# New orders on all engines, products of ones in TensorE's waits, a mask row read with stride zero, and two small terms of the layer norms moved to VectorE

## The chip, the cores and the metric

The kernel runs on one core of one Trainium2 chip. The metric is the device time of one execution in microseconds (us), and lower is better. A difference under about 1% cannot be told from no change for this kernel.

## The reference, cut to what matters

The input `x` has 4 batches of 512 tokens with 128 channels. Four blocks each add their result to `x`, and each takes the layer norm (mean removed, divided by the root of variance + 1e-5) of the `x` that the block before it left:

```python
x = x + L0_xattn(layernorm(x), ctx)        # one head, 32 keys per batch: softmax(q k / sqrt(128)) v, plus its own input, times Wo
x = x + L0_ffn(layernorm(x))               # 8 experts, the best one per token: gelu(x W1[e] + b1[e]) W2[e] + b2[e], times its gate
x = x + L1_xattn(layernorm(x), ctx, mask)  # 16 heads of 8 channels, 32 keys; score = where(mask, -1e30, score)
x = x + L1_ffn(layernorm(x))               # 16 experts of 96, the best 4 of 2 groups per token, plus one shared expert
# L1_ffn: sum over experts of combine[n, e] * (silu(x w1[e]) * (x w3[e])) w2[e]
```

All of it is float32. A token of one batch never needs another batch, apart from the sorting of tokens by expert in `L0_ffn`.

## The kernel before, in words

Each engine has a list of stages written out by hand, `ORDER`, with entries such as `pick:2` (stage and number), and it executes that list strictly from left to right. An engine that comes to a stage whose semaphore is not up waits there, and everything behind it in the list waits too. `BANKS` gives the users of each of the eight PSUM banks in order. `take` (L1174) makes TensorE wait until the user before in the same bank has been read out. The lists were made together, so a new order of one engine goes with new orders of the others and new banks.

Batches have the numbers 0 to 3, and the sorted tokens go in two groups: group 0 is batch 0, and group 1 is batches 1 to 3 (`GROUPS`). The stages that the change and the prediction touch are these:

- **Layer norms.** `statistics` (L867, VectorE) takes four BATCH_NORM_STATS and four BATCH_NORM_AGGREGATE into `mv` (mean and variance). It runs in `moments:b` (norm 1), `add:b` (norm 2, after x gets the first block's result), `comb:b` (norm 3) and `addx:b` (norm 4). `rstd_of` (L775, GpSimd, stages `rstd1` to `rstd4`) forms `ve` = variance + eps and `nm` = -mean, then `rstd` by a power, then `shift_of` = nm * rstd. The normalising itself is `vn` on VectorE for the three (norm, batch) pairs in `NORM_DVE`, and `an1` to `an4` on ScalarE for the rest.
- **First attention and routing.** `turn`, `score`, `shift`, `exp`, `soft`, `wturn`, `wcopy`, `own` and `mix` make the first attention of a batch. `pick:b` (VectorE, L938) chooses the expert of each token, and `lts`, `pexp`, `prob` make its gate. `rank:g` (TensorE) and `start:g` (VectorE) count the tokens and give each its row (`slot0`). `table:g` gives the expert of each tile of 128 rows.
- **Sorting.** `scatter:t` (GpSimd, one indirect DMA for each of 16 token tiles) writes the normalised tokens in sorted order to DRAM. SyncE's queue then loads expert weights and sorted tokens in one written order: for group 1 the weights of eight tiles, which wait for earlier tiles to be done, then a wait for all twelve scatters, then the first four pairs of tiles. `xt`, `xtc`, `th`, `tgelu`, `ty` and `yb` work a pair of tiles, `store` writes it back, and `fetch:t` (GpSimd, 16 indirect DMAs) brings a token tile back. `comb:b` adds it to x.
- **Second attention.** Stages `turn3`, `q`, `sc` (scores of one batch in four banks, begun with a product of ones and the mask row), then for each of four parts `max`, `shf`, `exp1`, `sum`, `inv`, `an`, `at`, `acopy`, `av`, and `addx`.
- **Second feed-forward.** `turn4`, `lg` (router logits), `hi4`, `lo4` (splitting in two float32r parts), then 13 blocks per batch of `gu` (six products of 512 columns), `silu`, `up`, `gm`, `snd`. The router is `ra`, `rb`, `rg`, `rt`, `rw` on VectorE, then `gt`, `gtc`, `e`, `ec`. `rgu` and `lgu` split the weights `gu1` once, ahead of all that.

## Time and profile before

| | |
|---|---|
| median of 3 runs | 278.08 us (275.36 to 278.18) |
| the profiled execution's own time | 276.97 us |
| its span, first to last instruction | 275.2 us |
| TensorE busy | 245.0 us (89%), mean granted clock 0.932 of full |
| VectorE, GpSimd, ScalarE busy | 177.2, 162.4, 141.6 us |

TensorE is busy for most of the span, but a busy share is a mean over stages with different limits. Up to about 112 us the work runs in a chain through all engines and the DMA queues. From there on TensorE has nearly always something to do. The granted clock tells at which of its two levels, 1.2 or 2.4 GHz (0.5 and 1.0), TensorE's array ran.

### The profile page before, as it was taken

Reading aid. Unit: us, or ns where it says so; the run is one execution under the profiler, and the core shown is the slowest. Engines: PE = TensorE matmul, PEld = TensorE weight load, DVE = VectorE, ACT = ScalarE, POOL = GpSimd, SP = SyncE. Lnnn points to the kernel's source line nnn. Section 1 sums busy time; section 2 is a strip of 40 time slices with the busy share of each in tenths; the row PEclk is TensorE's granted clock in tenths of the full one; section 3 lists DMA queues with packets and bytes.
Section 4 is the critical chain, followed back from the end, with each engine's and each line's share of the span. In section 5 each row is a group of like instructions: output and inputs, shape, how many; then the busy total and the mean of one; then the engine's idle time right before and its main releaser. Section 6 shows DMA issues by size and latency. Waiting matters only on the chain.

```text
span 275.2 us, 5255 instructions
## 1 busy us (share of the span) xinstructions
PE 245.0 (89%) x1714; PEld 212.9 (77%) x1714; DVE 177.2 (64%) x614; ACT 141.6 (51%) x280; POOL 162.4 (59%) x185
## 2 busy tenths in 40 slices
PE   8799778693779699799969999999999999999996
PEld 8698567583666698576858999888897888868995
DVE  1949799651495946686999689874395556934211
ACT  2486544496224994547667857854612447423200
POOL 0799783775860231577968886289351946007690
PEclk9979755997599999799998999999999999999999
DMA  6993830657419522111000001000000010000011
GB/s 196 389 377 150 261 86 15 179 167 209 114 24 304 152 61 58 30 48 29 23 0 2 1 2 38 2 2 0 0 2 0 0 40 0 1 2 0 0 40 38
DMA packets 19770, 20.96 MB, mean 76 GB/s; under 512 B 1936, under 2 KB 17696, under 8 KB 19488
## 3 DMA queue, kind: packets, MB, share of 16 engines
q1 hardware_dynamic: 14272, 15.88, 18.1%
q10 hardware_dynamic: 4448, 2.66, 3.3%
q0 software_dynamic: 1024, 2.10, 2.5%
q8 instruction: 14, 0.23, 0.3%
q14 instruction: 12, 0.10, 0.1%
HBM read 14.60 MB, written 6.03 MB: 75 GB/s over the span
## 4 chain that ended last, share of the span: by engine, by line
PE 57%; DVE 23%; issue 7%; DMA 6%; ACT 3%; POOL 2%; SPq 1%; POOLq 0%; ACTq 0%; DVEq 0%
PE bank L1158 51%; DVE x L1037 4%; PE bank L1356 3%; DVE st L870 3%; PE bank L1191 2%; DMA rows<-in_rows 2%; DMA xn<-sorted_y,slot 2%; PE bank L1312 1%; DMA sorted_y<-ys 1%; ACT hT L698 1%; DVE mv L873 1%; SPq L604 1%; DVE lr L942 1%; DMA xs<-sorted_x 1%; DVE ys L1027 1%
## 5 line engine op out<-in xcount | busy, mean ns | idle before, releaser
L850 POOL TENSOR_TENSOR hm<-act,gx 128x512 f32<-128x512 f32 x48 | 60.3, 1289 | 36.3 <-PE bank L1158 22.1
L757 ACT ACTIVATE act<-bank 128x512 f32<-128x512 f32 (+1 forms) x52 | 30.7, 596 | 44.8 <-PE bank L1158 33.4
L1130 DVE TENSOR_TENSOR act<-act,bank 128x512 f32<-128x512 f32 x48 | 31.6, 681 | 32.4 <-ACT act L757 32.2
L1158 PE MATMUL bank<-w,hm 128*128 128x128 f32 x384 | 45.6, 275 | 0.0
L1158 PE MATMUL bank<-xTh,gu1h 128*128 128x512 f32 (+1 forms) x104 | 43.9, 422 | 1.8 <-POOL xTl L843 1.7
L1158 PEld LDWEIGHTS bank<-w,hm 128*128 128x128 f32 x384 | 44.5, 192 | 0.8 <-issue 0.5
L1158 PE MATMUL bank<-xTl,gu1h 128*128 128x512 f32 (+1 forms) x104 | 41.9, 403 | 0.0
L1158 PE MATMUL bank<-xTh,gu1l 128*128 128x512 f32 (+1 forms) x104 | 41.4, 399 | 0.0
L837 POOL TENSOR_TENSOR an<-at,rz 128x512 f32<-128x512 f32 x16 | 16.7, 1048 | 25.0 <-DVE rz L1061 21.6
L698 ACT ACTIVATE hT<-bank,w 128x128 f32<-128x128 f32 x60 | 17.9, 367 | 24.8 <-PE bank L1158 19.8
L1158 PEld LDWEIGHTS bank<-xTh,gu1h 128*128 128x128 f32 (+1 forms) x104 | 19.8, 191 | 7.7 <-issue 2.9
L639 ACT ACTIVATE xn<-x,shift_of,rstd 128x128 f32<-128x128 f32 x52 | 21.4, 483 | 6.4 <-POOL shift_of L785 6.4
L1158 PE MATMUL bank<-V,aT 128*128 128x128 f32 (+1 forms) x160 | 24.1, 303 | 0.0
L1158 PEld LDWEIGHTS bank<-xTh,gu1l 128*128 128x128 f32 (+1 forms) x104 | 19.7, 190 | 5.1
L1158 PEld LDWEIGHTS bank<-V,aT 128*128 128x128 f32 (+1 forms) x160 | 21.8, 209 | 1.6 <-ACT aT L683 0.6
L1158 PEld LDWEIGHTS bank<-xTl,gu1h 128*128 128x128 f32 (+1 forms) x104 | 19.8, 190 | 4.2 <-issue 0.2
L1158 PE MATMUL bank<-xsT,w 128*128 128x128 f32 x120 | 19.6, 311 | 2.2 <-DVE xsT L1021 1.5
L805 POOL DMA_INDIRECT sorted_x<-xn,slot x16 | 16.0, 999 | 8.5 <-DVE slot L998 3.6
L830 POOL DMA_INDIRECT xn<-sorted_y,slot x16 | 15.5, 966 | 8.9 <-issue 4.5
L1158 PE MATMUL bank<-w,hT 128*128 x120 | 17.3, 290 | 3.6 <-ACT hT L698 3.6
L1158 PEld LDWEIGHTS bank<-xsT,w 128*128 128x128 f32 x120 | 17.5, 221 | 3.1 <-issue 2.1
L1158 PEld LDWEIGHTS bank<-w,hT 128*128 128x128 f32 x120 | 15.4, 201 | 5.1 <-issue 4.9
(184 smaller groups left out, 433.8 us busy)
## 6 DMA issues: line engine op xcount, KB each, us to landing
w<-in_w SPq DMA_DIRECT2D x30, 193.0 KB, 3.2
xs<-sorted_x SPq DMA_DIRECT2D x14, 128.0 KB, 2.8
sorted_y<-ys ACTq DMA_DIRECT2D x14, 128.0 KB, 3.0
wf<-in_gu SPq DMA_DIRECT2D x1, 1632.0 KB, 12.5
sorted_x<-zeros SPq DMA_DIRECT2D x1, 1216.0 KB, 15.1
x<-in_x SPq DMA_DIRECT2D x4, 256.0 KB, 6.2
w<-in_w SPq DMA_DIRECT2D x1, 1024.0 KB, 9.3
w<-in_w SPq DMA_DIRECT2D x1, 768.0 KB, 15.4
```

The lines of the kernel that those rows point to most:

```text
L639: nc.scalar.activation(normal(k, b)[:, j, :], x[:, b * TPB + j, :], ACT.Identity, bias=shift_of[:, ln(k, b), j:j + 1], scale=rstd[:, ln(k, ...
L698: last = nc.scalar.activation(hT0[:, n % 4, k, :], cut(bank[bank_of("th", n)], k), ACT.Gelu, bias=b1_tile[:, n % SLOTS0, k:k + 1])
L757: nc.scalar.activation(act[0:m, n % RING, :], bank[bank_of("g", n)][0:m, :], ACT.Silu).then_inc(s.silu_ready, 1)
L805: nc.gpsimd.indirect_dma_start(xs_dram[g][:, :], bass.IndirectOffsetOnAxis(ap=slot0[:, n:n + 1], axis=0), xn2[:, n, :], None).then_inc(s.s ...
L830: nc.gpsimd.indirect_dma_start(xn2[:, n, :], None, ys_dram[g][:, :], bass.IndirectOffsetOnAxis(ap=slot0[:, n:n + 1], axis=0))\
L837: nc.gpsimd.tensor_tensor(an1[:, n % 2, :, :], at1[:, n % 2, :, :], over(rz1[:, n % 2, :], KV), ALU.mult).then_inc(s.an1_ready, 1)
L850: nc.gpsimd.tensor_tensor(hm[:, n % RING, :], act[:, n % RING, :], gx[:, n // N1 % 2, :], ALU.mult).then_inc(s.hm_pool, 1)
L870: last = nc.vector.bn_stats(st[:, own, j, :], xc[:, j, :])
L1037: nc.vector.scalar_tensor_tensor(x[:, t, :], xn2[:, t, :], score0[:, t:t + 1], x[:, t, :], ALU.mult, ALU.add).then_inc(s.x2_ready, 1)
L1130: nc.vector.tensor_tensor(dst[0:m, c % RING, :], act[0:m, c % RING, :], bank[bank_of("u", c)][0:m, :], ALU.mult).then_inc(s.up_ready, 1)
L1158: return nc.tensor.matmul(dst, lhsT, rhs, start=start, stop=stop, skip_group_check=True)
L1356: last = nc.tensor.transpose(into[:, j, :], flat(an1[:, c % 2, QH * j:QH * j + QH, :]), ident)
```

## The change

The four engine orders and the banks are all replaced. The same stages are in them, with two exceptions: GpSimd's list has one `mask` in place of four, and TensorE's list has 27 new stages `fill`, each of which multiplies ones by ones twice, 512 columns wide, into a bank that nobody reads. Eight fills stand ahead of `v1:2`, one each ahead of `xt:4` and `ty:4`, eleven between `ty:5` and `regs:5`, two between `regs:5` and `xt:6`, and two on either side of `turn4:0`.

`nm` and `ve` are formed by VectorE at the end of `statistics` (13 and 16 of them). The first step of `pick` takes two instructions in place of four. `maskrow` keeps 32 columns per batch, and TensorE reads it with stride zero for the 16 heads. The file also gets stages and tensors (`w2h`, `high`, `low`, `oT`, `addt`, ...) for a split second product, which only entries of `SPLIT` and `GX_PSUM` would use; both sets are empty and no order names those stages.

```diff
 # TensorE (the new order up to the second feed-forward; then two of the later lines)
+        "warm:64 kv:0 kv:1 fold:0 value:0 wT:0 fill:39 fill:0 route:0 kv:2 wr:0 turn:0 turn:1 vr:0 score:0 own:0 own:1 "
+        "score:1 wturn:0 turn:2 turn:3 mix:0 mix:1 score:2 wturn:1 own:2 own:3 score:3 rank:0 mix:2 mix:3 own:4 own:5 own:6 "
+        "fill:33 own:7 kv:3 regs:0 regs:1 wturn:2 fill:16 fill:17 mix:4 mix:5 fill:12 wturn:3 mix:6 mix:7 fill:32 v1:0 v1:1 "
+        "fill:36 v1:2 xt:0 rank:1 xt:1 th:0 xt:2 xt:3 th:1 regs:2 th:2 ty:0 th:3 th:4 th:5 ty:1 th:6 th:7 ty:2 regs:3 regs:4 "
+        "fill:5 xt:4 v1:3 th:8 th:9 ty:3 xt:5 th:10 fill:11 ty:4 ty:5 fill:3 fill:29 fill:1 fill:15 fill:28 fill:24 fill:13 "
+        "fill:30 fill:10 fill:26 fill:35 regs:5 fill:27 fill:31 xt:6 th:11 xt:7 th:12 xt:8 th:13 ty:6 xt:9 th:14 th:15 th:16 "
+        "ty:7 ty:8 turn3:0 th:17 th:18 q:0 ty:9 sc:0 xt:10 th:19 th:20 ty:10 xt:11 th:21 xt:12 th:22 th:23 th:24 ty:11 xt:13 "
+        "at:0 at:1 th:25 ty:12 xt:14 th:26 av:0 th:27 xt:15 av:1 at:2 th:28 at:3 av:2 av:3 th:29 ty:13 ty:14 ty:15 fill:14 "
+        "fill:22 turn4:0 fill:37 fill:34 lg:0 gu:0 gu:1 gu:2 gu:3 gu:4 gu:5 gt:0 snd:0 gu:6 gu:7 gu:8 turn3:1 e:0 gu:9 gu:10 "
+        "q:1 snd:1 turn3:2 sc:1 snd:2 snd:3 snd:4 snd:5 gu:11 q:2 at:4 snd:6 sc:2 snd:7 snd:8 at:5 av:4 snd:9 at:6 av:5 "
...
+        "gu:46 snd:36 gt:3 snd:37 e:3 gu:47 gu:48 gu:49 gu:50 gu:51 snd:38 snd:39 snd:40 snd:41 snd:42 snd:43 snd:44 snd:45 "
 # ScalarE
-        "bq1:0 bf:0 kv:0 kv:1 fold:0 unturn:0 an1:1 exp:0 an1:2 wcopy:0 unturn:1 unturn:2 an1:3 rgu:0 rgu:1 rgu:2 rgu:3 "
+        "bq1:0 bf:0 kv:0 kv:1 fold:0 an1:1 kv:2 unturn:0 an1:2 unturn:1 an1:3 exp:0 rgu:0 rgu:1 rgu:2 rgu:3 rgu:4 rgu:5 "
+        "rgu:6 wcopy:0 exp:1 unturn:2 rgu:7 wcopy:1 unturn:3 exp:2 an2:0 kv:3 exp:3 wcopy:2 wcopy:3 an2:1 tgelu:0 an2:2 "
+        "tgelu:1 tgelu:2 tgelu:3 store:0 tgelu:4 tgelu:5 tgelu:6 store:1 pexp:0 pexp:1 store:2 pexp:2 pexp:3 tgelu:7 an2:3 "
 # GpSimd
-        "rstd2:2 rstd2:3 scatter:8 scatter:9 scatter:10 scatter:11 scatter:12 scatter:13 scatter:14 scatter:15 kblk:2 vblk:2 "
-        "fetch:0 fetch:1 fetch:2 fetch:3 vblk:3 lgu:5 lgu:6 lgu:7 rstd3:0 kblk:3 an:0 an:1 an:2 an:3 rstd4:0 lo4:0 fetch:4 "
+        "rstd1:0 wnorm:0 rstd1:1 rstd1:2 mask:0 kblk:0 rstd1:3 kblk:1 kblk:2 kblk:3 lgu:0 lgu:1 lgu:2 lgu:3 lgu:4 lgu:5 "
+        "lgu:6 lgu:7 rstd2:0 scatter:0 scatter:1 scatter:2 scatter:3 vblk:0 vblk:1 rstd2:1 vblk:2 vblk:3 rstd2:2 scatter:4 "
+        "scatter:5 scatter:6 rstd2:3 scatter:7 scatter:8 scatter:9 scatter:10 scatter:11 scatter:12 scatter:13 scatter:14 "
+        "scatter:15 fetch:0 fetch:1 fetch:2 fetch:3 rstd3:0 an:0 an:1 an:2 an:3 rstd4:0 lo4:0 fetch:4 fetch:5 fetch:6 "
+        "fetch:7 fetch:8 fetch:9 fetch:10 fetch:11 rstd3:1 fetch:12 fetch:13 fetch:14 rstd3:2 gm:1 gm:2 gm:3 gm:4 gm:5 gm:6 "
 # VectorE
-        "bo16:0 soft:0 vr:0 pick:0 add:0 start:0 table:0 shift:1 shift:2 shift:3 soft:1 lts:0 soft:2 soft:3 add:1 pick:1 "
-        "pick:2 pick:3 prob:0 xtc:0 start:1 xtc:1 table:1 add:2 add:3 yb:0 xtc:2 yb:1 xtc:3 lts:1 lts:2 lts:3 v1:0 yb:2 "
+        "bias:0 moments:0 wnorm:0 wred:0 moments:1 wscale:0 moments:2 wT:0 value:0 route:0 vn1:0 moments:3 wr:0 bo16:0 vr:0 "
+        "shift:0 soft:0 shift:1 soft:1 pick:0 shift:2 add:0 start:0 table:0 soft:2 shift:3 pick:1 soft:3 pick:2 add:1 pick:3 "
+        "add:2 xtc:0 start:1 xtc:1 table:1 add:3 xtc:2 yb:0 xtc:3 lts:0 lts:1 lts:2 yb:1 lts:3 v1:0 v1:1 yb:2 v1:2 prob:0 "
+        "prob:1 xtc:4 prob:2 prob:3 v1:3 xtc:5 yb:3 yb:4 yb:5 xtc:6 xtc:7 xtc:8 comb:0 yb:6 xtc:9 yb:7 vn3:0 yb:8 yb:9 "
...
 # stages
-                pool.wait_ge(s.ln_var[k], b + 1)
-                link(nc.gpsimd.tensor_scalar(ve[:, own, :], mv[:, own, :, 1], EPS, None, ALU.add))
-                if not on_dve(k, b):
-                    link(nc.gpsimd.tensor_scalar(nm[:, own, :], mv[:, own, :, 0], -1.0, None, ALU.mult))
-                settle()
+                pool.wait_ge(s.ln_var[k], sum(1 if on_dve(k, c) else 2 for c in range(b + 1)))
                 nc.gpsimd.tensor_tensor(rstd[:, own, :], ve[:, own, :], mhalf[:, :], ALU.pow).then_inc(s.ln_rstd[k], 1)
...
-                last.then_inc(s.ln_var[k], 1)
+                step(last)
+                if not on_dve(k, b):
+                    nc.vector.tensor_scalar(nm[:, own, :], mv[:, own, :, 0], -1.0, None, ALU.mult).then_inc(s.ln_var[k], 1)
+                nc.vector.tensor_scalar(ve[:, own, :], mv[:, own, :, 1], EPS, None, ALU.add).then_inc(s.ln_var[k], 1)
...
-                        for j in range(2):
-                            last = nc.vector.tensor_scalar(lr0[:, c, 2 * h + j, :], own_part(n)[:, j, C:MIX],
-                                                           rstd[:, ln(0, c), 2 * h + j:2 * h + j + 1], None, ALU.mult)
+                        last = nc.vector.tensor_tensor(lr0[:, c, 2 * h:2 * h + 2, :], own_part(n)[:, :, C:MIX],
+                                                       over(rstd[:, ln(0, c), 2 * h:2 * h + 2], E0), ALU.mult)
...
-                    nc.gpsimd.tensor_scalar(maskrow[:, n, :, :], rows_of(mask8[:, n * KV:(n + 1) * KV], H1), -BIG / KV, None,
-                                            ALU.mult).then_inc(s.mask_ready, 1)
+                    nc.gpsimd.tensor_scalar(maskrow[:, :, :], mask8[:, :].rearrange("p (b k) -> p b k", b=B), -BIG / KV, None, ALU.mult)\
+                        .then_inc(s.mask_ready, 1)
...
-                        mm(into[r][:, :], onesb[heads(r), :], flat(maskrow[heads(r), c, :, :]), stop=False)
+                        mm(into[r][:, :], onesb[heads(r), :], maskrow[heads(r), c, :].unsqueeze(1).broadcast_to([KV, H1, KV]),
+                           stop=False)
...
+                elif name == "fill":
+                    into = take("fill", c)
+                    for _ in range(2):
+                        mm(into[:, :], onesb[:, :], onesb[:, :].unsqueeze(1).broadcast_to([P, 4, P]))
```

## Rows read from the trace of the kernel before

**Rows 1.** The page: granted TensorE clock in 40 slices; shares of the last-ending chain.

```profile
PEclk9979755997599999799998999999999999999999
PE 57%; DVE 23%; issue 7%; DMA 6%; ACT 3%; POOL 2%; SPq 1%; POOLq 0%; ACTq 0%; DVEq 0%
```

**Rows 2.** Windows: stretch, length, busy time by engine, granted clock, DMA share, GB/s.

```profile
0.00:44.76 44.76, 37.37 (x267) 32.73 (x268) 32.09 (x168) 22.59 (x55) 30.14 (x46) 0.81 0.66 224
44.76:82.82 38.06, 27.48 (x182) 24.90 (x181) 22.54 (x84) 19.11 (x51) 27.56 (x33) 0.82 0.46 130
82.82:111.92 29.10, 24.20 (x214) 21.52 (x214) 17.18 (x54) 20.52 (x44) 6.68 (x7) 1.00 0.47 136
111.92:272.57 160.65, 155.98 (x1054) 133.76 (x1054) 104.96 (x311) 79.41 (x134) 98.04 (x99) 0.98 0.04 11
45.75:47.72 1.97, 1.97 (x11) 1.97 (x10) 1.90 (x11) 0.76 (x3) 1.47 (x2) 0.50 0.11 37
```

**Rows 3.** Windows of half clock, same columns.

```profile
30.80:47.90 17.10, 14.30 (x76) 12.31 (x75) 14.66 (x71) 6.40 (x15) 11.43 (x15) 0.50 0.33 103
64.90:75.20 10.30, 6.93 (x30) 6.07 (x31) 2.99 (x9) 2.76 (x6) 7.00 (x8) 0.50 0.49 147
```

**Rows 4.** Timeline of VectorE: start, length, instruction, idle before and its releaser.

```profile
19.09 0.74 DVE L942 TENSOR_SCALAR lr<-bank,rstd 128x8 f32<-128x8 f32 x4 [3.05 <-PE bank L1158]
...
40.72 0.78 DVE L950 TENSOR_TENSOR oh<-lr,m 128x32 f32<-128x32 f32 x1
41.53 0.19 DVE L951 TENSOR_TENSOR oh<-oh,pack_a 128x32 f32<-128x32 f32 x1
...
44.59 0.17 DVE L998 CAST slot<-zf 128x12 int32<-128x12 f32 x1
...
74.76 4.02 DVE L1037 SCALAR_TENSOR_TENSOR x<-xn,score,x 128x128 f32<-128x128 f32 x4
...
120.14 1.14 DVE L1037 SCALAR_TENSOR_TENSOR x<-xn,score,x 128x128 f32<-128x128 f32 x4 [0.77 <-DMA xn<-sorted_y,slot]
```

**Rows 5.** Timeline of ScalarE, the weight split; DMA view, its load's time to landing.

```profile
20.46 2.69 ACT L691 CAST gu1h<-wf 128x408 fp32r<-128x408 f32 x6
...
wf<-in_gu SPq DMA_DIRECT2D x1, 1632.0 KB, 12.5
```

**Rows 6.** Groups by line: busy and mean ns, idle before; then two lines' own durations.

```profile
L782 POOL TENSOR_TENSOR rstd<-ve,mhalf 128x4 f32<-128x4 f32 x16 | 16.8, 1047 | 1.3
L825 POOL TENSOR_SCALAR maskrow<-mask 128x512 bf16<-128x512 uint8 x4 | 5.9, 1504 | 0.0
L778 POOL TENSOR_SCALAR ve<-mv 128x4 f32<-128x4 f32 x16 | 3.8, 240 | 12.8 <-DVE mv L873 12.1
...
L942 DVE TENSOR_SCALAR lr<-bank,rstd x16: 194/217/226, 19.1 to 40.0; 128x8 f32<-128x8 f32 x16
L1072 DVE TENSOR_SCALAR sg<-sg x4: 160/444/1075, 111.9 to 231.2; 128x64 f32<-128x64 f32 x4
```

**Rows 7.** Timelines of GpSimd and SyncE's queue, group 1's scatters to batch 0's fetches.

```profile
45.05 1.21 POOL L805 DMA_INDIRECT sorted_x<-xn,slot  x1 [3.60 <-DVE slot L998]
...
63.59 0.96 POOL L805 DMA_INDIRECT sorted_x<-xn,slot  x1 [0.30 <-issue]
...
68.99 1.01 POOL L830 DMA_INDIRECT xn<-sorted_y,slot  x1 [2.36 <-DMA sorted_y<-ys]
...
74.78 3.05 POOL L821 TENSOR_TENSOR gu1l<-wf,gu1h 128x408 fp32r<-128x408 f32 x3
...
67.95 1.92 SPq L582 DMA_DIRECT2D xs<-sorted_x  x4
```

**Rows 8.** Timeline of TensorE, second feed-forward: two products back to back; a wait.

```profile
118.41 0.40 PE L1158 MATMUL bank<-xTh,gu1h 128*128 128x512 f32 x1
118.64 0.40 PE L1158 MATMUL bank<-xTl,gu1h 128*128 128x512 f32 x1
...
143.56 0.61 PE L1158 MATMUL bank<-maskrow,onesb 32*128 32x512 bf16 x4 [2.24 <-DVE sc L1052]
```

187 lines of the change are left out of this document (140 added, 47 removed), and 79 rows, old and new, of tables (BANKS, ORDER).

## The prediction

> **What bounds the kernel now.** I read the page first. TensorE is at half clock in several of the first 17 slices and once later, and over half of the chain that ended last is TensorE's [rows 1]. Then I cut the span into four stages and read the windows [rows 2]. The reader is to see in them how far TensorE's busy time falls short of the stretch. Up to 44.76 (the cast that gives the tokens of group 1 their rows) TensorE sits idle for 7.4 us and runs at 0.81 of its clock. Up to 82.82 (`turn3:0`) it is idle for 10.6 us at 0.82. Up to 111.92 (`gu:0`) it is idle for 4.9 us at full clock. In the last 160.65 us it is idle for 4.7 us, and the missing 0.02 of clock makes some 3.3 us of lost work. So the last stage is TensorE's and can give at most 8.0 us. The second stage holds the most slack, and there a chain through GpSimd and the queues sets the end.
>
> In that chain [rows 7] I read the starts. The first of twelve scatters starts at 45.05, the last at 63.59, 18.5 us later. Back to back they stand 1.26 us apart (0.96 of work and 0.30 of issue in the last one's row, and most of the twelve are alike), so eleven steps need 13.9 us; the other 4.7 are two `rstd2` put between them and the wait for ScalarE behind these. SyncE's queue loads the first sorted tokens at 67.95, when the last scatter has landed (4.4 us after its start). The fetches of batch 0 start at 68.99. Batch 0's `comb` takes 4.02 us at 74.76, while GpSimd splits weights (`lgu`, 3.05 us from 74.78), and batch 1's takes 1.14 us at 120.14, with no GpSimd arithmetic beside it [rows 4, 7].
>
> **The change, part by part.** Positions in the new stage one are laid out by hand from durations of the old one.
>
> *Stage one, to the row numbers of group 1.* VectorE paces it: busy 32.1 of 44.8 us [rows 2]. What the new order adds: `add:2` stands ahead of `start:1`, 1.97 us [rows 2]. `wcopy:0` stands behind seven `rgu` on ScalarE. Six take 2.69 us [rows 5], so seven take 3.1. Their weights are issued at 6.1 and take 12.5 us to land, 18.7. So `wcopy:0` ends near 23 and `pick:0` starts near 24 instead of 19.1 [rows 4]. In exchange `shift:1` and `soft:1` are done by then (1.4 us), a net 3.7 later. Each `statistics` gets one or two more instructions, about 0.15 each: I take the 0.16 of the shortest TENSOR_SCALAR [rows 6]. Three sets behind `pick:0` make 0.9 us. What it takes away: `lts:0` and `prob:0` move behind (1.1). Each `pick` loses two of four instructions of 0.22 [rows 6], 4 x 0.35 = 1.4. Slowed steps like the 0.78 us one at 40.72, against 0.19 for its neighbour [rows 4], 1.8 in all, fell beside GpSimd arithmetic that now comes earlier; half of it may return. Waits of VectorE behind `pick:0` shrink by some 1.3. Sum: 1.97 + 3.7 + 0.9 - 1.1 - 1.4 - 1.8 - 1.3 = +1.0, and with half of the slowed steps back, +1.9. I take **+2.0**, with -1 and +4 as ends. TensorE's half clock from 30.8 to 47.9 [rows 3] buys little here, since TensorE isn't what ends last. The eight fills and `v1:0` to `v1:2` ahead of `rank:1` are costed at nothing: VectorE's `pick:3` and `add:2` cover them. If `vblk:2` comes late on GpSimd, `start:1` waits instead.
>
> *Stage two, to `turn3:0`.* `rstd2:2` moves ahead of the scatters and `rstd2:3` costs one power and one product, 1.3 us [rows 6]. `ve` and `nm` (0.24 each, 0.3 with issue) have left GpSimd. The last scatter then starts 0.3 + 13.9 + 1.3 = 15.5 us after the row numbers, where it was 18.8. The landing adds 4.4 and the tokens land 2.3 later, at +22.2, where `xt:6` stood at +25.5. The fetches wait for `store:5`. It depends on tiles 0 to 10, at full clock and with `pexp` gathered, so with fewer table loads on ScalarE. I put the first fetch at +17.5 to +20, against +24.2. Four fetches and a landing later (+6.5) `comb:0` has its data, and it takes 1.14 us because all `lgu` are done, saving 2.9. It then ends near +28.5, against +34.0. But `vn3:0` stands behind `yb:7`, and `turn3:0` behind `ty:8`. TensorE's own work from `xt:6` to there is 9 to 9.5 us, which gives +31.6 against +38.1. So **-6.5**, ends -3 and -8. The 13 fills before `xt:6` take 13 x 2 x 0.233 = 6.1 us (start to start of two products [rows 8]) and stand between `ty:5` near +16 and +22.2: covered, just. At half clock they take 12.
>
> *Stage three, to `gu:0`.* TensorE is busy for 24.2 of 29.1 us. The same stages are in it, `ty:14` and `ty:15` now ahead of `turn4:0`, and four fills (1.9 us) lie where `vn4:0` and the split of batch 0's input are awaited. **-0.2**, ends -2 and +2.
>
> *Stage four.* The order behind `gu:0` issues the eight fetches for batches 1 and 2 together and takes `comb:3`, which GpSimd's arithmetic slows there as it does `comb:0`, out of the softmax of batch 1. That softmax made TensorE wait 2.24 us at 143.56 [rows 8] and cost a stretch of half clock after it (1.7 us). Following the new order part by part I find TensorE's work ahead of `at:4` to `av:11` as long as VectorE's four instructions for a part, so that this wait and one of the two half-clock stretches go, and some 1.5 us of the router waits. **-5.0**, ends -8 and 0. In the end stretch 14 instead of 19 `snd` follow `gu:51`, and GpSimd's products have 13 us for six of 1.3: no gain, no loss. Should that cover be gone, the last products would wait.
>
> *Edits at nothing.* The mask: one instruction of a sixteenth of 4 x 512 columns instead of 5.9 us [rows 6], on a GpSimd that has time there. The stride-zero read keeps 512 columns; no row has such a read of 16 bits with this form, so 0 to 0.4 us for 16 products, taken as 0. Unused tensors and branches issue nothing.
>
> Sum: +2.0 - 6.5 - 0.2 - 5.0 = -9.7 us, against the profiled execution's 276.97: 267.3. The median of the runs is 1.1 higher, so against it I get 268.4. I predict **268.5**.
>
> *A rule against it.* VectorE's 64-column TENSOR_SCALAR took 0.16 us alone and up to 1.075 beside a product of GpSimd [rows 6]. The Trainium skill (SBUF - State Buffer, "Who interferes with whom") says that `tensor_scalar` can enter a mode that needs the port pair shared with GpSimd, and that the one which starts second is blocked for the whole instruction. By that rule `nm` and `ve` could each wait for a GpSimd instruction; whether their short strided inputs fall under it, the row doesn't show.
>
> **The rivals.**
> 1. *The moved terms are blocked on VectorE.* In stages one and two nine sets of statistics, with GpSimd busy for two thirds of the first [rows 2]. A wait is at most the 1.05 us of a power or a split [rows 6], half on average: 9 x 0.5 = 4.5 us, and 1 more behind it. 274.0. For: the spread of that TENSOR_SCALAR. Against: the other small ones of VectorE show no such spread.
> 2. *Slower: the fills are in the way.* 27 fills in TensorE's written order, 12.6 us at full clock. If TensorE reaches `fill:3` later than `xt:6`'s data, or its clock has fallen, the 13 cost 6 to 12 us on the path, the four around `turn4:0` up to 3.7, and stage one's chain through `rank:1` the rest. It decides from 10 us of fills on the path at stages two and three: 282. Against: 10.6 us of idleness in stage two.
> 3. *The head start is given back.* Batches 1 to 3 come later than TensorE can use them, stage four stays at 160.65 or loses 1: 273.5 to 274.5. For: it has 98% of a bound that doesn't move. Against: the fetches start as early as `gu:0` does.
> 4. *The fills don't do what they say:* the clock falls all the same and they run at half speed in part. 2.5 us of stage two and 1.7 of stage four fail, and 3 are added: 275.7.
> 5. *More than the forecast:* stage one is no longer than before and stage four gives 8: 263.5.
>
> **How the numbers follow.** The forecast has 0.55, rivals 1 to 5 have 0.12, 0.06, 0.10, 0.07 and 0.10. 268.5 is the forecast's. The range 262.5 to 275.5 holds rivals 1, 3 and 5 and the ends of the terms taken not all at once, and leaves out rival 2, half of rival 4 and little else. A measurement of this kernel tells about 1% from no change: faster means under 275.3, slower over 280.9. Faster: 0.55 + 0.10 + 0.10 (rival 1) + 0.08 (rival 3) + 0.02 (rival 4) = 0.85. Slower: rival 2, 0.06. The same: 0.09.
>
> **What would show it.** Right: row numbers of group 1 near 46 to 48; the last scatter 15.5 us behind them; batch 0's `comb` in about 1.2 us; `turn3:0` near 78.5; `gu:0` near 107; TensorE's granted clock at 1.0 from 45 on and idle for under 3 us behind `gu:0`. Wrong: row numbers past 51, TensorE still in its fills when sorted tokens have landed, half clock inside them, `nm` or `ve` of 0.5 us and more, or a `gu:0` near 107 with an end past 270, which would be rival 3.

## The result, and the profile after

The changed kernel takes 276.22 us (median of 20 runs, 270.93 to 279.12) against 277.09 us for the kernel before (20 runs, 275.25 to 283.09). The ratio is 0.986, with a 95% interval of 0.982 to 0.990: 1.4% faster, where 268.5 us (3.1%) had been forecast, and outside the forecast's range. The ratio takes only each kernel's runs within 1.5% of its own fastest, which leaves out fifteen of the changed kernel's twenty (and four of the other's), and the medians of all runs are only 0.3% apart.

The profiled execution took 276.95 us with a span of 275.1 us. That of before took 276.97, so these two are equal in time: what the comparison of the two traces shows is how a gain in one stage is spent in others. From its page come the busy times, the granted TensorE clock in 40 slices, and the chain of waits by engine. These answer to [rows 1].

```profile
PE 252.6 (92%) x1768; PEld 215.7 (78%) x1768; DVE 175.8 (64%) x635; ACT 142.9 (52%) x282; POOL 150.1 (55%) x153
PEclk9997579977999999979999999999999999999999
PE 76%; DVE 6%; DMA 6%; issue 4%; SPq 3%; ACT 3%; POOL 1%; POOLq 0%; ACTq 0%
```

Seen as a whole the clock did what was hoped: from the 11th slice on there is one 7, and the rest are 9s. Inside the first 10 slices it still falls.

The windows by stage answer to [rows 2] (start and end, length, busy time by engine, granted clock, DMA share, GB/s).

```profile
0.00:52.26 52.26, 42.70 (x304) 36.46 (x304) 34.11 (x177) 22.32 (x54) 30.37 (x41) 0.87 0.56 192
52.26:87.73 35.47, 29.06 (x185) 23.69 (x186) 18.25 (x83) 15.92 (x47) 17.91 (x19) 0.90 0.49 138
87.73:118.71 30.98, 27.04 (x226) 22.73 (x226) 17.26 (x55) 20.69 (x45) 6.55 (x7) 1.00 0.45 130
118.71:272.50 153.79, 153.76 (x1054) 132.85 (x1054) 105.73 (x323) 83.94 (x138) 95.26 (x87) 0.99 0.04 11
```

| stage | before | after | measured | forecast |
|---|---|---|---|---|
| one, to the row numbers of group 1 | 44.76 | 52.26 | +7.5 | +2.0 |
| two, to `turn3:0` | 38.06 | 35.47 | -2.6 | -6.5 |
| three, to `gu:0` | 29.10 | 30.98 | +1.9 | -0.2 |
| four, to TensorE's last product | 160.65 | 153.79 | -6.9 | -5.0 |

A faster execution of the same changed kernel (experiment 13, 274.24 us) has 50.96, 35.40, 30.94 and 152.47 us in the four stages, which is +6.2, -2.7, +1.8 and -8.2 against the kernel before. The picture is the same in it: stage one is where the forecast is furthest off.

Stage four gave more than was forecast: TensorE has 0.03 us of idleness left in it, where it had 4.67, and at a clock of 0.99 its busy time is 2.2 us less. The other three stages together were to give 4.7 us. They cost 6.8, which is all of it.

**Stage one.** VectorE's timeline (start, length, instruction, count, idle time before and what ended it), with the rows where it waited or was slowed:

```profile
23.12 0.29 DVE L1003 TENSOR_REDUCE z<-s 128x4 f32<-128x128 f32 x1 [3.48 <-ACT s L715]
...
24.02 0.31 DVE L1012 TENSOR_TENSOR lr<-bank,rstd 128x16 f32<-128x16 f32 x2
...
25.10 0.96 DVE L1021 TENSOR_TENSOR oh<-oh,pack_a 128x32 f32<-128x32 f32 x1
...
26.31 0.75 DVE L1023 TENSOR_TENSOR oh<-oh,z 128x32 bf16<-128x32 f32 x1
...
29.83 0.17 DVE L944 TENSOR_SCALAR nm<-mv 128x4 f32<-128x4 f32 x1
29.91 0.16 DVE L945 TENSOR_SCALAR ve<-mv 128x4 f32<-128x4 f32 x1
31.83 0.19 DVE L1054 TENSOR_TENSOR over<-bank,pack_a 128x32 f32<-128x32 f32 x1 [1.76 <-PE bank L1238]
...
33.16 0.17 DVE L1068 CAST slot<-zf 128x4 int32<-128x4 f32 x1
...
39.24 0.29 DVE L1003 TENSOR_REDUCE z<-s 128x4 f32<-128x128 f32 x1 [2.25 <-ACT s L715]
...
40.86 0.17 DVE L1012 TENSOR_TENSOR lr<-bank,rstd 128x16 f32<-128x16 f32 x1 [0.58 <-PE bank L1238]
...
46.70 1.08 DVE L1023 TENSOR_TENSOR oh<-oh,z 128x32 bf16<-128x32 f32 x1
...
52.17 0.17 DVE L1068 CAST slot<-zf 128x12 int32<-128x12 f32 x1
```

`pick:0` starts at 24.02. The row numbers of group 0 are cast at 33.16 and those of group 1 at 52.17. In the kernel before, VectorE's timeline has the same points at 19.09 [rows 4], at 25.47 and at 44.59 [rows 4], and behind `pick:0` two waits:

```profile
25.47 0.17 DVE L998 CAST slot<-zf 128x4 int32<-128x4 f32 x1
...
31.58 0.42 DVE L964 TENSOR_TENSOR x<-x,bank 128x256 f32<-128x256 f32 x1 [0.84 <-PE bank L1158]
...
32.49 0.42 DVE L964 TENSOR_TENSOR x<-x,bank 128x256 f32<-128x256 f32 x1 [0.49 <-PE bank L1158]
```

So 4.9 us are lost up to `pick:0` and 2.8 from there to group 0's row numbers, and between the two row numbers lie 19.0 us where there were 19.1. VectorE worked 2.0 us more than before in this stage (34.11 against 32.09) and stood idle 5.5 us more. So 5.5 of the 7.5 us are waiting and 2.0 are work.

The chain that ended last says what it waited for (start, length, what). ScalarE's timeline has the two places.

```profile
5.85 13.39 DMA wf<-in_gu
19.27 1.11 ACT gu1h L728 x3
20.57 1.83 ACT gu1h L728 x4
22.40 0.48 ACT aT L720
22.93 3.46 PE bank L1238 x18
...
29.84 8.77 PE bank L1238 x41
```

```profile
19.27 3.14 ACT L728 CAST gu1h<-wf 128x408 fp32r<-128x408 f32 x7 [1.38 <-DMA wf<-in_gu]
22.31 0.57 ACT L720 COPY aT<-bank 32x512 f32<-32x512 f32 x1
...
38.64 0.37 ACT L687 ACTIVATE vT<-bank,pack_a 128x128 f32<-128x128 f32 x1 [5.52 <-PE bank L1238]
38.91 0.30 ACT L715 ACTIVATE s<-s 128x128 f32<-128x128 f32 x1
```

The load of the second feed-forward's weights is now on the critical chain: seven casts wait for it, `wcopy:0` (L720) stands behind them, and TensorE behind that. Then TensorE falls behind its own list, from 24 to 38 us at a granted clock of 0.51, with products of `score`, `mix` and `own` and one fill (0.94 us from 36.95 on) queued. The chain lies on it nearly without a break from 22.93 to 41.2 us. `exp:3` (38.91), a function of 0.30 us, stands on ScalarE behind `kv:3`, which waits 5.52 us for TensorE's `kv:3` at the end of that list. VectorE's wait at 39.24 is for this `exp:3`.

What held nearly as forecast is `rank:1`: its products end at 49.6, behind `v1:0` to `v1:2` and the fills, and VectorE comes to them at 50.52 without a wait.

**Stage two.** Timelines of TensorE and of GpSimd, which answer to [rows 7]:

```profile
72.67 5.78 PE L1238 MATMUL bank<-onesb 128*128 128x512 bf16 x26
79.59 0.44 PE L1403 MATMUL bank<-pack_a,xs 128*128 128x128 f32 x2 [1.15 <-DMA xs<-sorted_x]
```

```profile
67.51 0.96 POOL L859 DMA_INDIRECT sorted_x<-xn,slot  x1 [3.22 <-ACT xn L676]
...
71.29 0.96 POOL L859 DMA_INDIRECT sorted_x<-xn,slot  x1 [0.30 <-issue]
77.57 0.98 POOL L884 DMA_INDIRECT xn<-sorted_y,slot  x1 [5.32 <-DMA sorted_y<-ys]
```

Counted from the start of the cast at 52.17 (the prediction counted from its end, 0.17 us later), the last scatter stands at +19.1 (forecast +15.5, before +19.0), the tokens' load on SyncE's queue at +25.4, the first fetch at +25.4 (forecast +17.5 to +20) and `xt:6` at +27.4 (forecast +22.2). `scatter:12` waits 3.22 us for `an2:3`, which has `pexp:0` to `pexp:3`, two table loads and `tgelu:7` ahead of it on ScalarE. The 26 fill products take 5.78 us, 0.22 each, and end 1.15 us before `xt:6` has its data: they are covered, as forecast.

The chain that ended last doesn't go through the last scatter here. It goes through SyncE's queue:

```profile
72.63 0.54 DVE ys L1097 x2
...
74.79 0.33 SPq L612
...
75.16 2.27 SPq L641
...
77.53 2.01 DMA xs<-sorted_x
79.59 0.45 PE bank L1403 x2
```

The weight loads of group 1 (L612) stand in that queue ahead of the token loads, and each later one waits until an earlier pair of tiles is done. The last of them goes out behind `yb:5` (L1097, done at 73.17), then SyncE reads the experts of the remaining tiles (L641), and only then the tokens' load starts. By that time the last scatter, which started at 71.29, is 6.2 us old.

### The profile page after: what moved, and what is told of

Read it like the earlier page. It is cut to its first block, busy times and chain, and to the rows that moved or that the text cites. A ratio compares the mean times of both kernels' runs of the same rounds, so it can differ in the third digit from the quotient of the medians.

```text
span 275.1 us, 5345 instructions
## 1 busy us (share of the span) xinstructions
PE 252.6 (92%) x1768; PEld 215.7 (78%) x1768; DVE 175.8 (64%) x635; ACT 142.9 (52%) x282; POOL 150.1 (55%) x153
## 3 DMA queue, kind: packets, MB, share of 16 engines
q1 hardware_dynamic: 14272, 15.88, 18.1%
## 4 chain that ended last, share of the span: by engine, by line
PE 76%; DVE 6%; DMA 6%; issue 4%; SPq 3%; ACT 3%; POOL 1%; POOLq 0%; ACTq 0%
PE bank L1238 71%; DMA wf<-in_gu 5%; PE bank L1448 3%; PE bank L1278 1%; ACT gu1h L728 1%; DVE st L938 1%; PE bank L1403 1%; SPq L641 1%; DMA xs<-sorted_x 1%; SPq L630 1%; DVE x L1034 1%; ACT hT L735 1%; DVE xsT L1091 1%; SPq L627 1%; PE bank L1347 0%
## 5 line engine op out<-in xcount | busy, mean ns | idle before, releaser
L1238 PE MATMUL bank<-w,hm 128*128 128x128 f32 x384 | 47.1, 277 | 0.0
L1238 PE MATMUL bank<-xTh,gu1h 128*128 128x512 f32 (+1 forms) x104 | 42.8, 411 | 1.1 <-POOL xTl L897 1.1
L1200 DVE TENSOR_TENSOR act<-act,bank 128x512 f32<-128x512 f32 x48 | 30.9, 680 | 16.4 <-ACT act L815 16.4
L836 POOL TENSOR_TENSOR rstd<-ve,mhalf 128x4 f32<-128x4 f32 x16 | 16.4, 1025 | 31.4 <-DVE ve L945 31.3
L735 ACT ACTIVATE hT<-bank,w 128x128 f32<-128x128 f32 x60 | 17.5, 370 | 24.3 <-PE bank L1238 24.2
L1238 PE MATMUL bank<-V,aT 128*128 128x128 f32 (+1 forms) x160 | 22.2, 287 | 2.9 <-ACT aT L720 2.9
L1238 PE MATMUL bank<-onesb 128*128 128x128 bf16 (+1 forms) x118 | 20.5, 342 | 3.2 <-issue 2.2
L1238 PEld LDWEIGHTS bank<-V,aT 128*128 128x128 f32 (+1 forms) x160 | 20.1, 197 | 4.0 <-ACT aT L720 3.8
L1238 PE MATMUL bank<-xsT,w 128*128 128x128 f32 x120 | 18.6, 292 | 4.3 <-DVE xsT L1091 2.5
L1238 PEld LDWEIGHTS bank<-xsT,w 128*128 128x128 f32 x120 | 16.2, 204 | 5.9 <-issue 4.6
```

What stands on the lines that cost most here:

```text
L735: last = nc.scalar.activation(hT0[:, n % 4, k, :], cut(bank[bank_of("th", n)], k), ACT.Gelu, bias=b1_tile[:, n % SLOTS0, k:k + 1])
L836: nc.gpsimd.tensor_tensor(rstd[:, own, :], ve[:, own, :], mhalf[:, :], ALU.pow).then_inc(s.ln_rstd[k], 1)
L1200: nc.vector.tensor_tensor(dst[0:m, c % RING, :], act[0:m, c % RING, :], bank[bank_of("u", c)][0:m, :], ALU.mult).then_inc(s.up_ready, 1)
L1238: return nc.tensor.matmul(dst, lhsT, rhs, start=start, stop=stop, skip_group_check=True)
```

## The experiments

Two theories stood at first. A: ScalarE's order in stage one (`wcopy:0` behind the casts) and TensorE's half clock behind it cost the 5 us that were missing. B: the 27 fills and the new orders of TensorE's list are themselves in the way. What stage four gives was to be found by itself.

**1. `wcopy:0` ahead of the casts** (the changed kernel otherwise).
```
- exp:0 rgu:0 ... rgu:6 wcopy:0 exp:1 unturn:2 rgu:7
+ exp:0 wcopy:0 exp:1 unturn:2 rgu:0 ... rgu:7
```


> The changed kernel with one move on ScalarE: wcopy:0, exp:1 and unturn:2 stand ahead of rgu:0 again. Theory A (the weight split ahead of wcopy:0 empties TensorE, its clock falls, and the backlog of the first attention then runs at half clock): wcopy:0 near 20 instead of 22.3 us, row numbers of group 1 at 47 to 49 instead of 52.2, whole time 4 to 6 us under the changed kernel. Theory B (the fills are in the way): within 1 us of the changed kernel. Theory C (nm and ve on VectorE cost the time): within 1 us too.

Measured: 273.71 us against 277.24, ratio 0.987 (0.984 to 0.991), from four runs of it. By the ratio that is no gain over the changed kernel (0.986). In its profiled execution (276.12 us, the slowest of the four) TensorE's clock is at half for most of 12 to 33 us, `wcopy:0` still stands at 22.87, now behind TensorE, and the row numbers come at 53.04. In this execution the casts explain nothing, since TensorE is as late as they are.

**2. No fills** (the 27 `fill` entries taken out of TensorE's list and of the banks).


> The changed kernel without its 27 fills, all else in place. Theory B (fills in the way, many at half clock, 27 x 0.47 to 0.93 us): 3 to 8 us faster than the changed kernel. Theory A: the fills of stage one cost up to 2 us at half clock, those ahead of xt:6 keep the clock up and save 1 to 3 us behind it, sum -1 to +3 us against the changed kernel. Theory C: no change from where the fills lie, within 1 us.

Measured: 279.50 us against 277.24, ratio 1.004 (1.000 to 1.008). This is 3.3 us above the changed kernel's median. Its window of 12 to 40 us:

```profile
12.00:40.00 28.00, 27.59 (x132) 25.73 (x133) 15.93 (x78) 13.51 (x32) 18.87 (x22) 0.51 0.50 177
```

TensorE is busy for 27.59 of 28 us at half clock, does 132 instructions, and the row numbers come at 53.92. One such window doesn't show what the fills do, since the changed kernel has one at 0.51 with them too (experiment 9). The mean granted clock of whole executions does: it is 0.896 to 0.925 in the ten runs without fills and 0.938 to 0.975 in the changed kernel's twenty. Taken together the fills are worth more than they cost. Theory B, and rival 2, fall. Which of the 27 earn it, this run doesn't tell.

**3. The order of before up to `lg:0`, the changed order behind it** (the code of before).


> The kernel before up to lg:0, fetch:4, hi4:0 and ra:0 (orders and banks), and from there the orders and banks of the changed kernel; no fill in it, nm and ve on GpSimd. Theory A says that the second feed-forward gained 6.9 us (153.8 against 160.65) and the part before it lost them: 5 to 7 us faster than the kernel before, ratio 0.975 to 0.982. If the gain of the second part came from elsewhere (a better clock or from nm and ve off GpSimd), 0 to 3 us.

Measured: 273.03 us, ratio 0.983 (0.977 to 0.989), four runs. Stage four takes 154.98 us:

```profile
117.62:272.60 154.98, 154.48 (x1054) 133.28 (x1054) 105.10 (x312) 84.13 (x138) 98.22 (x99) 0.98 0.04 11
```

That is 5.7 us less than before, with the clock of the window at 0.98 as before. So the new order of stage four is by itself worth some 1.7%, about as much as the whole change or more. The same profile showed something unexpected. Its stage one is that of the kernel before, instruction for instruction, and its row numbers come at 50.69 us instead of 44.59.

**4. The changed instructions in the old orders** (`nm`, `ve`, the one mask, the stride-zero read and the shorter `pick`, no fills).


> The changed kernel's instructions (nm and ve on VectorE, pick in fewer instructions, one mask instruction, stride-zero read) in the orders and banks of the kernel before; no fill. Theory C (the moved terms are blocked beside GpSimd): 2 to 5 us slower than the kernel before. Theory A: VectorE gets 2 us in stage one and gives back 1.4, GpSimd loses 10 us of work: 0 to 2 us faster than the kernel before.

Measured: 277.81 us, ratio 0.998 (0.993 to 1.003). The edits of code show no gain by themselves, and no cost.

**5. The kernel before once more**, one execution.


> The kernel before once more, for its profile. Theory D (where TensorE's clock falls in the first 48 us is not fixed by the kernel, and stage one is as long as the clock makes it): the group 1 row numbers stand anywhere from 44 to 51 us and the stretches of half clock lie elsewhere than in the profile of before. Theory E (stage one is paced by VectorE, as predicted): within 1 us of 44.8.

Measured: 275.63 us, row numbers at 44.51, `gu:0` at 111.25, stage four 160.35. It repeats the profile of before within 1 us at each point.

**6. Seven more fills in stage one**, on top of experiment 1.
```
+ fill:50 ahead of vr:0; fill:51..53 ahead of mix:0; fill:54, 55 ahead of rank:0; fill:56 ahead of own:4
```


> The changed kernel with wcopy:0, exp:1 and unturn:2 ahead of rgu:0, and seven more fills in stage one: one ahead of vr:0, three ahead of mix:0, two ahead of rank:0, one ahead of own:4. Theory D: full clock from 14 to 45 us, row numbers at 46 to 49, whole time 1 to 4 us under the same kernel without the seven (273.7). If the clock doesn't set stage one, or the seven stand in the way (3.3 us at full clock, 6.5 at half): 0 to 4 us above it.

Measured: 276.24 us, ratio 0.998 (0.993 to 1.003), worse than experiment 1. The clock stayed full to 32 us, and group 0's row numbers came at 31.25 instead of 33.16. Then TensorE's timeline has this:

```profile
33.33 1.04 PE L1238 MATMUL bank<-onesb 128*128 128x512 bf16 x2 [3.52 <-DVE s L999]
```

The fill ahead of `own:4` was given the bank of `score:3`, so it waited 3.52 us for VectorE's `shift:3`, with real work queued behind it. The clock fell there all the same, and group 1's row numbers came at 52.71. A fill is free only if nothing that it waits for is later than the work behind it.

**7. The kernel before, with `lgu:5` to `lgu:7` ahead of `scatter:4`** on GpSimd.


> The kernel before with one move on GpSimd: lgu:5 to lgu:7 ahead of scatter:4, into its wait for the row numbers, instead of beside batch 0's comb. If VectorE's adds are slowed by GpSimd's arithmetic, comb:0 takes 1.2 instead of 4.0 us and turn3:0 comes 2 to 3 us earlier, the whole 1.5 to 3 us under the kernel before. If comb:0 waited for its data in that time, under 0.5 us.

Measured: 274.72 us against 277.05, ratio 0.991 (0.987 to 0.995). `comb:0` on VectorE:

```profile
76.53 1.13 DVE L1036 SCALAR_TENSOR_TENSOR x<-xn,score,x 128x128 f32<-128x128 f32 x4
```

1.13 us where [rows 4] have 4.02: this step of the forecast was right, and moving the split alone gives 0.9% where the whole change gives 1.4% (the two intervals overlap).

**8. A mixed version**: stages one to three in the order of before with the split moved as in 7 and 12 fills of its own, stage four and the code of the changed kernel.


> The first part of the kernel before and the second of the changed one (cut ahead of lg:0), with nm and ve on VectorE, lgu:5 to lgu:7 ahead of scatter:4 and 12 fills in TensorE's waits of the first part. The cut alone gave 273.0. With comb:0 freed (2 us) and half clock around xt:6 gone (2 us): 268 to 271. If the fills stand in the way: 272 to 275.

Measured: 271.58 us against 277.05, ratio 0.978 (0.970 to 0.985), four runs. Row numbers at 48.34, `gu:0` at 113.61, stage four 154.2.

Now the question was narrower: why the same stage one ends at such different times, and which waits in the changed one belong to the order.

**9. The changed kernel once more**, one execution.


> The changed kernel once more, for one look: is the lost time of stage one in the order or in the single execution? If it is the order, group 1's row numbers come at 51 to 53 us again (52.17 before), whatever stretch runs at half clock; if it was that execution's clock, they come at 46 to 49 us.

Measured: 279.52 us, group 0's row numbers at 35.50 and group 1's at 54.54. The order is slow in another execution too, slower still. Its window from 12 to 40 us, and then the same window of the first profile and of experiment 11, whose order of stage one is the same:

```profile
12.00:40.00 28.00, 27.38 (x129) 25.17 (x130) 15.74 (x78) 13.42 (x32) 18.94 (x22) 0.51 0.51 182
```

```profile
12.00:40.00 28.00, 23.60 (x143) 20.76 (x143) 16.86 (x81) 14.23 (x35) 20.76 (x24) 0.76 0.58 203
```

```profile
12.00:40.00 28.00, 23.96 (x163) 20.26 (x163) 19.31 (x91) 14.87 (x37) 22.12 (x25) 0.88 0.63 223
```

At a granted clock of 0.51, 0.76 and 0.88 the row numbers come at 54.54, 52.17 and 49.38. Experiments 13 and 15, with the same stage one again, have 50.87 at 0.82 and 51.20 at 0.88. With the first stage of before the same window has 0.77 in the profile of before (44.59) and 0.57 in experiment 3 (50.69). At about the same 0.76 the new order is thus 7.6 us later than the old, and at 0.51 against 0.57 3.9 us. So the clock moves the end of stage one by some 3 to 5 us within one order, not evenly (51.20 has the higher clock of the two), and the new order is later than the old at either level. The nearest pair is experiments 3 and 9, whose clocks are alike in both halves of the stretch too (0.55 and 0.53 from 12 to 24 us, 0.53 and 0.50 from 24 to 38): 3.9 us. In the first pair the halves differ (0.86 and 1.00, then 0.74 and 0.51). These are comparisons between executions: no run sets the clock.

**10. `exp:3` ahead of `an2:0` and `kv:3`**, with experiment 1's move.
```
- exp:2 an2:0 kv:3 exp:3
+ exp:2 exp:3 an2:0 kv:3
```


> Changed: on ScalarE wcopy:0, exp:1 and unturn:2 stand ahead of the eight rgu casts (as in the run with wcopy ahead alone), and exp:3 ahead of an2:0 and kv:3. Theory A, exp:3 is held behind kv:3, which waits 5.52 us for TensorE's kv:3: VectorE's soft:3 loses its wait of 2.25 us (39.24 us, from ScalarE) and row numbers of group 1 come at 49 to 51 instead of 52 to 53 us; against wcopy ahead alone (ratio 0.987) 0.5 to 2 us are gained, ratio 0.980 to 0.986. Theory B, TensorE's backlog at half clock sets pick:2: soft:3 comes earlier, VectorE waits the same time longer for bank of rank:3, row numbers stay at 52 to 53 us, ratio 0.985 to 0.989.

Measured: 277.41 us against 277.03 (12 runs, 271.09 to 283.85), ratio 0.992 (0.988 to 0.997), so neither theory's ratio came. In its profiled execution (271.09 us) the clock holds (0.94 from 12 to 40 us). ScalarE's and VectorE's timelines:

```profile
19.72 0.58 ACT L719 COPY aT<-bank 32x512 f32<-32x512 f32 x1 [2.03 <-PE bank L1346]
```

```profile
34.07 0.28 DVE L1002 TENSOR_REDUCE z<-s 128x4 f32<-128x128 f32 x1
...
36.33 0.17 DVE L1011 TENSOR_TENSOR lr<-bank,rstd 128x16 f32<-128x16 f32 x1 [1.44 <-PE bank L1237]
```

`soft:3` (34.07) has lost its wait, and TensorE takes 1.44 us of it back. Between the row numbers of the groups lie 17.7 us, in this execution and in that of experiment 12 (30.31 to 48.03, 35.16 to 52.87), where the order without this move has 18.1 to 19.0 in six (the first profile, experiments 1, 9, 11, 13 and 15). The move is worth 0.4 to 1.3 us of stage one, at a full clock and at half. Theory A put 2.25 on it. `wcopy:0` at 19.72 shows what the other move gives, 2.6 us, if TensorE isn't late itself. In the times this is lost in the spread of the clock: the twelve runs go with their granted clock, from 271.09 us at 0.975 to 283.85 at 0.909.

**11. `an2:3` ahead of `pexp:0`** on ScalarE (the changed kernel otherwise).


> Changed: on ScalarE an2:3 stands ahead of pexp:0 to pexp:3 and tgelu:7. Theory A, scatter:12 waits 3.22 us only for an2:3 and the wait sets the end of stage two: the last scatter comes 2.5 to 3.2 us earlier behind the row numbers (16 to 16.6 us instead of 19.1), xt:6 with it, and the time is 1 to 3 us below the changed kernel's (ratio to the kernel before 0.975 to 0.983). Theory B, the first fetch, which waits 5.32 us for store:5, and the products behind it set turn3:0: the scatter moves, turn3:0 does not by more than 0.7 us, ratio 0.984 to 0.989.

Measured: 276.41 us against 277.03, ratio 0.999 (0.995 to 1.002). `scatter:12` no longer waits and the last scatter stands at +16.2. `xt:6` stands at +24.9 (74.32 against 49.38), the first fetch at +23.2, and `turn3:0` at +34.2, where the changed kernel has +35.6 and +35.5 (experiment 13). That is 1.3 us earlier, between the two theories, and TensorE waits the last 1.06 us of it for VectorE's `vn3:0`, which the fetches feed. The time shows none of it.

Nor is the scatter what moved `xt:6`. SyncE's queue loads the tokens 6.5 us behind the start of the last scatter, and 2.4 us behind its last weight load, as in the changed kernel. In this execution `yb:5` is done at +18.6 instead of +21.0, at a mean clock of 0.95 from the row numbers to there instead of 0.83, and the weight loads and the tokens follow it.

**12. All three moves on ScalarE.**


> All three moves on ScalarE: wcopy:0 ahead of the rgu casts, exp:3 ahead of kv:3, an2:3 ahead of pexp:0. If the waits lie one behind the other on the path, as theory A of both says, the gains add: row numbers at 49 to 51 us, last scatter 16 to 17 us behind them, turn3:0 at 82 to 84.5 us instead of 87.7, ratio 0.968 to 0.978. If other work takes their place, the ratio is that of the better single move, 0.981 to 0.987.

Measured: 279.09 us against 277.03, six runs, five of them above 278.7 and one at 273.80, too uneven for a ratio. Its profile had half clock from 13 us on and row numbers at 52.87. Whether the gains add in the time can't be read from it. But stage two can: the last scatter stands at +16.2, as in experiment 11, and yet `xt:6` is at +28.6 and `turn3:0` at +36.7, later than in the changed kernel. The tokens' load starts 10.2 us behind the last scatter and 2.4 us behind the last weight load.

**13. The changed kernel timed again** beside three more.


> The changed kernel timed again beside the others of this chip. If its order draws a lottery of the granted clock (row numbers of group 1 at 52.17 us and at 54.54 us with the same instructions), its runs spread from 271 to 280 us with a median of 275 to 277.5 us; if the first comparison was typical, the ratio is 0.982 to 0.990 again.

Measured: 274.56 us against 278.16, ratio 0.990 (0.985 to 0.995), six runs from 273.54 to 275.99. The first comparison holds, and here the medians show it too, 1.3% apart.

**14. `add:2` behind `table:1`**, as before the change.
```
- pick:3 add:2 xtc:0 start:1 xtc:1 table:1 add:3
+ pick:3 xtc:0 start:1 xtc:1 table:1 add:2 add:3
```


> The changed kernel with add:2 behind table:1 on VectorE, as it was before the change (rstd2:2 behind scatter:6 on GpSimd; tot:1 and rank:1 in the banks of v1:0 and v1:2, since the changed order had bound add:2 to them; v1:0 to v1:2 behind rank:1 on TensorE). Theory A, VectorE's instructions between the row numbers of group 0 and of group 1 set stage one's end, and add:2 (2.2 us: 0.75 + 0.87 + 0.38 and two small ones) is one of them: the row numbers come 1.8 to 2.3 us earlier at the same clock (47 to 48 us where the clock is full, 50 where it is half), the last scatter 16 to 20 us behind them. Theory B, TensorE sets it: the row numbers move by less than 0.7 us at the same clock. In the time, by A, 0 to 2 us less than the changed kernel's median on this chip; by B none.

Measured: 281.42 us against 278.16, ratio 1.014 (1.010 to 1.019), 2.5% above experiment 13. The row numbers come at 47.33, 15.75 us behind those of group 0 instead of 18.8, 3.1 us earlier at the same clock (0.82 from 12 to 40 us in both). That is more than `add:2`'s 2.2: `v1:0` to `v1:2` moved behind `rank:1` in the same edit, and the run doesn't part the two. Then the tail is longer: `xt:6` is at +36.3 (83.59) instead of +26.3. The banks changed with the order (`Vblk` waits for TensorE's bank on GpSimd until 48.50 and 50.20, and the scatters stand behind it; `scatter:12` waits 5.38 us for ScalarE at 71.24), so this run doesn't tell what `add:2` itself gives the tail. The last weight load goes out at 79.00 and the tokens 2.4 us later, here too.

**15. Half of each later weight row** (from the ninth tile of block 0 on, only half the columns are moved and the rest is left out).


> The changed kernel, with only half the columns of each weight row moved from the ninth tile of block 0 on (the rest of those weights is left out, so the values of these tiles are not the reference's). Theory A, the eight weight loads that SP issues between 64 and 75 us (244 GB/s in 74 to 78 us) hold up the last scatters, the stores and the token load: the tokens go out 3.5 us or less behind the last scatter instead of 5.3, xt:6 comes at 24 to 25.5 us behind the row numbers instead of 27.4 to 27.9, and the time falls by 1.5 to 3 us. Theory B, the scatters' and stores' own latency sets it: 27 us or more behind the row numbers, no change of the time above 1 us.

Measured: 276.84 us, ratio 0.992 (0.987 to 0.996). The windows of 70 to 74 us, with half the weights and of experiment 13:

```profile
70.00:74.00 4.00, 4.00 (x21) 1.86 (x21) 0.55 (x3) 0.00 (x0) 1.30 (x2) 1.00 0.71 179
```

```profile
70.00:74.00 4.00, 4.00 (x22) 1.98 (x21) 0.72 (x3) 0.00 (x0) 1.15 (x2) 1.00 0.93 277
```

The traffic falls from 277 to 179 GB/s, and `xt:6` (77.10 and 77.12) stays within 0.4 us of its place behind the row numbers (+25.9 and +26.3). So the bytes of the weight loads don't hold the tokens up. Their place in the queue is another matter, and the edit left it alone. From the traces, in us:

| execution | last scatter starts | last weight load is out | tokens' load starts | behind the scatter | behind the weights |
|---|---|---|---|---|---|
| before | 63.59 | 65.07 | 67.95 | 4.4 | 2.9 |
| after | 71.29 | 75.12 | 77.53 | 6.2 | 2.4 |
| experiment 11 | 65.60 | 69.70 | 72.13 | 6.5 | 2.4 |
| experiment 12 | 69.09 | 76.83 | 79.25 | 10.2 | 2.4 |
| experiment 13 | 70.50 | 72.50 | 74.91 | 4.4 | 2.4 |
| experiment 15 | 70.65 | 72.27 | 74.93 | 4.3 | 2.7 |

In none of the traces does the tokens' load start less than 2.4 us behind the last weight load or less than 4.0 behind the last scatter. Whichever comes last sets it: the scatter before the change, the weight loads in the first profile after it, both in experiment 13. That the weight loads hold it is read from these rows. No run moved them in the queue.

**16. The mixed version timed again.**


> The mixed version (stages one to three in the order of before, with its split moved off comb:0 and 12 more fills, stage four and the code of the changed kernel) timed again: it had four timed runs, 270.16 to 277.69 us. If its gain is real the ratio is 0.972 to 0.985 and its median 271 to 274 us; if it was the draw of the clock, 275 to 277 us like the changed kernel.

Measured: 273.29 us against 278.16, ratio 0.983 (0.979 to 0.988), six runs, beside 0.990 for the changed kernel on the same chip. It beats the kernel before by 1.7 to 2.2% in the two comparisons, though its profile here had its row numbers only at 51.09. That it beats the changed kernel too isn't shown: their medians are 0.5% apart and the intervals overlap. Stage four takes 153.23 us in this execution, and `comb:0` is no longer slowed; no run takes its gain apart further.

## Why the prediction missed

The direction was right by the ratio, and the sum was not: 276.95 us in the profile against 267.3, which is 5.5 us in stage one, 3.9 in stage two, 2.1 in stage three and -1.9 in stage four.

*Stage one, +2.0 forecast, +7.5 measured. This is the step that failed.* The term up to `pick:0` was nearly right: a start near 24 and `wcopy:0` near 23 were forecast, 24.02 and 22.31 to 22.88 came. The statistics cost what was said: `nm` and `ve` take 0.17 and 0.16 us. Two terms failed.
- "Waits of VectorE behind `pick:0` shrink by some 1.3." They grew: 1.76, 2.25, 0.58 and 0.22 us make 4.8, where 0.84 and 0.49 make 1.3. The sum had put them at nothing, so this is an error of 4.8 us, the larger part of what went wrong (the stage is 5.5 us off in all; some smaller terms came out better). In experiment 13's faster execution the waits behind `pick:0` are 2.5 us, all for TensorE, of an error of 4.2. I had laid VectorE's instructions out one behind the other, took it for what paces the stage because it had the most work in it, and never did the same for TensorE's list at the clock that I had read in [rows 3], nor for ScalarE's list behind `kv:3`. "TensorE's half clock buys little here, since TensorE isn't what ends last" is the sentence that was wrong: the chain lies on TensorE from 22.93 to 41.2 us. The same order ends at 54.5 us at 0.51 of the clock, at 52.2 at 0.76, and at 49.4 to 51.2 at 0.82 to 0.88 (experiment 9). The clock alone isn't the miss: at like clock, in experiments 3 and 9, the new order still ends 3.9 us later than the old. How the 7.5 us divide between the order and the place of the half clock (0.51 from 24 to 38 us, against 0.74 before) stays open. Experiment 10 shows the second wait, 0.4 to 1.3 us net.
- "Slowed steps, half of it may return", a gain of 0.9. The steps at 25.10, 26.31 and 46.70 took 0.96, 0.75 and 1.08 us beside neighbours of 0.19: 2.2 us in all, so nothing was gained.

With the clock nearly full in this stretch, and two waits on ScalarE moved away (experiment 10), the row numbers come at 48.0, the late end of what was forecast. The layout was that of a full clock, and the profile on which it rested had 0.81.

*Stage two, -6.5 forecast, -2.6 measured.* `xt:6` came at +27.4 and not at +22.2, and that is more than the whole miss: from `xt:6` to `turn3:0` it took 8.1 us, where 9 to 9.5 were laid out. The forecast hung `xt:6` on the last scatter, "+15.5" and a landing of 4.4. The scatter's own place was missed, at +19.1, since `scatter:12` waits 3.2 us for `an2:3`: I counted `pexp`'s gathering as a gain and not what it was moved in front of. But the scatter isn't what ends last. The step that failed is "`ty:5` near +16". `yb:5` behind it is done only at +21.0 (before, at +20.0), SyncE's last weight load waits for it, and the tokens stand behind that load; the sum has no term for this. Experiments 11 and 12 both bring the last scatter to +16.2, and `xt:6` is at +24.9 in one and at +28.6 in the other. The fetch's "+17.5 to +20" failed by 5 us or more for the same reason, as `store:5` stands behind `yb:5` too. Why `ty:5` is that late is only read from the trace: from 54 to 73 us TensorE has a mean clock of 0.82, and two pauses of 1.78 and 2.16 us for which no releaser is named, at the places where it reads the experts of the next tiles (`regs:2`, and `regs:3` with `regs:4`). No run parts them. `comb:0` in 1.2 us and the covered fills were right.

*Stage three, -0.2 forecast, +1.9 measured*, inside its ends. TensorE is busy for 2.8 us more: eight fill products (2.1 us) and five products of the feed-forward that used to lie ahead of `turn3:0`. Its idleness shrank by 1 us only. The four fills don't lie on the path, as TensorE's timeline shows:

```profile
113.83 1.03 PE L1238 MATMUL bank<-onesb 128*128 128x512 bf16 x4
114.75 1.10 PE L1278 MATMUL bank<-pack_a,xn 128*128 128x128 f32 x4
...
118.71 0.45 PE L1238 MATMUL bank<-xTh,gu1h 128*96 128x512 f32 x1 [1.12 <-POOL xTl L897]
```

`turn4:0` (114.75) can't start before VectorE's `vn4:0`, whose first of four parts runs from 114.35 on, and `gu:0` waits 1.12 us for GpSimd's `xTl`, behind two steps of ScalarE. What came late is the attention's last product: VectorE's `addx:0` starts 23.3 us behind `turn3:0`, where it was 20.6 (111.02 and 103.40), with more products of the feed-forward ahead of it.

*Stage four, -5.0 forecast, -6.9 measured*, inside its ends. The idle 4.7 us are gone altogether (the 2.24 us wait of [rows 8] among them), and so is a stretch of half clock. Experiment 3 gives 5.7 us of it by itself.

*The edits at nothing* were right within what can be told (experiment 4).

*The rivals.* 1, the moved terms blocked, was wrong in size (0.17 and 0.16 us), though not in kind: in experiment 10 one `nm` took 0.56 us. 2, the fills in the way, was wrong (experiment 2). 3, the head start given back, has it the wrong way round: there was no head start, and stage four gained all the same. 4, fills that don't hold the clock, forecast 275.7 us and is nearest in number. It is right for stage one, where the clock fell from 24 us on in spite of the fills, but it had put its price on stages two and four, and there the clock rose, from 0.82 to 0.90 and from 0.98 to 0.99. None of the five had TensorE's backlog in stage one, nor the weight loads in stage two, as its place. Stage one's own bound was +4, and this is why the range was too narrow.

*What stays open.* What makes TensorE's clock fall near 13 us in some executions and at 24 us or later in others, with the same instructions, no run told. It happened with the old stage one (experiments 3 and 16) as with the new (experiments 1, 9 and 12), so it is no property of the change. The twelve runs of experiment 10 lie 12.8 us apart, which is more than the change gives. Not shown either is how much of stage one's loss an order with TensorE's list laid out anew would give back.
